# Layer 0 of a two-layer mixture-of-experts kernel: routing from logits, weight splits on another engine, dense products in another order

## The diff under test

Layer 0's top 2 and its one-hot rows are taken from the logits instead of from the softmax; the softmax of the two chosen values is worked out later, beside the combining weights. The splits of the first two slot experts' weights, and the clears of the hidden buffers, go from GpSimd to VectorE. The spreads of the combining weights are made expert by expert, the first behind the first turning of gathered rows, the second within the loop over slot experts. The slot experts' second down product runs over all 128 rows instead of 48 (the other rows hold zeros). The rests get their own buffers for split hidden values and one joint tile of combining weights. The dense chunk of the rests has its weights rounded ahead of the last rows' copy, its products are put around the first down products, and the dense down products go half by half.

```diff
@@ weights of the rests, buffers
+        rest_parts = w1_hi[:, DENSE_W:DENSE_W + HALF], w1_hi[:, 6 * DENSE_W:6 * DENSE_W + HALF]
+        def parts_of(c, s):
+            if c != ED:
+                return hid_hi[s], hid_lo[s]
+            return (q_hi[1][:, 0:HALF], q_lo[1][:, 0:HALF]) if s == 0 else rest_parts
+        def hid_place(n):
+            return {2 * ED - 1: 2 * ED, 2 * ED: 2 * ED - 1}.get(n, n)
@@ GpSimd
-            for q in range(2):
-                pool.wait_ge(q_whi, q + 1)
-                nc.gpsimd.tensor_tensor(q_lo[q][:, 0:Q_GU], q_raw[q][:, 0:Q_GU], q_hi[q][:, 0:Q_GU].bitcast(F32),
-                                        ALU.subtract).then_inc(q_wlo0, 1)
-            pool.wait_ge(s_x0t, 4)
-            for v in (*q_hA, *q_hC):
-                nc.gpsimd.memset(v, 0.0).then_inc(s_pad, 1)
@@ ScalarE
+            def comb_of_rests(e):
+                of = slice(e * REST_AT, (e + 1) * REST_AT)
+                act.wait_ge(s_sprS, 2 * e + 2)
+                A.activation(comb_b2[of], comb_b[e][of], ACT.Copy).then_inc(s_cb2, 1)
...
-                if q:
+                if q == 0:
+                    spread(1)
+                else:
                     q_rows(q - 1)
+                    if q <= ED:
+                        comb_of_rests(q - 1)
...
-            q_rows(ES - 1)
             _, hi, _ = w_of(ED)
...
-            for s in range(2):
+            q_rows(ES - 1)
+            for s in range(2):
+                silu_of(L0, 4 + s, s)
                 hid_high(L0, 2 + s, s)
-            for s in range(2):
-                silu_of(L0, 4 + s, s)
-            for s in range(2):
                 hid_high(L0, 4 + s, s)
@@ VectorE
-                for e in range(ED):
-                    of = slice(e * REST_AT, (e + 1) * REST_AT)
-                    ins = V.tensor_tensor(hid[s][of], prod[s][of], comb_b[e][of, half(s)], ALU.mult)
-                ins.then_inc(s_h, 1)
+                dve.wait_ge(s_cb2, ED)
+                V.tensor_tensor(hid[s][:], prod[s][:], comb_b2[:, half(s)], ALU.mult).then_inc(s_h, 1)
...
-            shift(logit_ps[:, 0:NT * E0].rearrange("p (t e) -> p t e", t=NT), E0).then_inc(s_rlg, 1)
-            softmax(E0, 1)
-            top(E0)
+            chain(V.tensor_copy(r_gate[:, :, 0:E0], logit_ps[:, 0:NT * E0].rearrange("p (t e) -> p t e", t=NT)))
+            for t in range(NT):
+                ins = V.max(r_top[:, t, :], r_gate[:, t, 0:E0])
+            chain(ins)
...
             product(L0, 2, 0, prod[2])
+            for q in range(2):
+                q_weights_low(q)
+            dve.wait_ge(s_x0t, 4)
+            for v in (*q_hA, *q_hC):
+                ins = V.memset(v, 0.0)
+            chain(ins)
+            product(L0, 3, 1, prod[3])
             q_turned_low(0)
-            product(L0, 3, 1, prod[3])
-            dve.wait_ge(s_pad, 4)
...
-            q_shared(ES // 2 - 1)
             raw, hi, lo = w_of(ED)
...
-            for s in range(2):
-                hid_low(2 + s, s)
+            q_shared(ES // 2 - 1)
             dve.wait_ge(s_cleared, 16)
             for s in range(2):
                 product(L0, 4 + s, s, prod[s])
                 weigh(ED, s)
-            for s in range(2):
+                hid_low(2 + s, s)
                 hid_low(4 + s, s)
@@ TensorE
-                    return T.matmul(ps, q_hC[b][rest, at:at + P], of[rest, H:2 * H], start=False, stop=stop)
+                    return T.matmul(ps, q_hC[b][:, at:at + P], of[:, H:2 * H], start=False, stop=stop)
...
-            gate_up(L0, 1, 1, 0)
-            comb_spread()
+            for s in range(2):
+                gate_up(L0, 1, 1, s)
             q_turn_in(0)
-            gate_up(L0, 1, 1, 1)
+            comb_spread(0)
             for q in range(ES):
                 q_gate_up(q)
                 if q + 1 < ES:
                     q_turn_in(q + 1)
-                if q:
+                if q == 0:
+                    comb_spread(1)
+                else:
                     q_down(q - 1)
             q_down(ES - 1)
+            pe.wait_ge(q_hid, 2 * ES)
+            gate_up(L0, ED, 0, 0)
             pe.wait_ge(q_o1, ES // 2)
             pe.wait_ge(q_o2, ES)
-            pe.wait_ge(q_hid, 2 * ES)
             for s in range(2):
                 down(L0, 0, 0, s, start=True)
-            for s in range(2):
-                gate_up(L0, ED, 0, s)
-            for c in range(1, ED + 1):
-                for s in range(2):
+            gate_up(L0, ED, 0, 1)
+            for s in range(2):
+                for c in range(1, ED + 1):
                     down(L0, c, c % 2, s)
             add_rows()
```

More of the change, by code:

```diff
@@ L154, in carve @@
             return parts_of
-        comb_b0, comb_b1, _, small = carve(w1_raw, [N, N, N, SM_SPLIT])
+        comb_b0, comb_b1, comb_b2, small = carve(w1_raw, [N, N, N, SM_SPLIT])
         wsel8, wblk, *prod, q_spare = carve(w1_raw1, [NT * S * SUBJ, NT * P] + [HALF] * 4 + [Q_DN])
@@ L318, in build @@
         s_x0t, s_x0c, s_x0 = sem("x0_rows_done"), sem("x0_rows_in_sbuf"), sem("x0_in_dram")
-        s_zero, s_cleared, s_pad = sem("zeros_ready"), sem("choice_rows_cleared"), sem("pads_ready")
+        s_zero, s_cleared, s_cb2 = sem("zeros_ready"), sem("choice_rows_cleared"), sem("comb_of_rests_ready")
         s_rkr, s_oh0, s_slot0 = sem("rank_read"), sem("slot0_onehots"), sem("slots0_done")
         q_get, q_put = sem("get0_ready"), sem("put0_ready")
-        q_whi, q_wlo0, q_wlo = sem("q_w_hi_ready"), sem("q_w_lo_first_ready"), sem("q_w_lo_ready")
+        q_whi, q_wlo = sem("q_w_hi_ready"), sem("q_w_lo_ready")
         q_turn, q_xh, q_xl = sem("q_turned"), sem("q_turned_hi"), sem("q_turned_lo")
@@ L473, in q_gate_up @@
                 if q >= 2:
-                    sp.wait_ge(q_wlo0 if q < 4 else q_wlo, q - 1 if q < 4 else q - 3)
+                    sp.wait_ge(q_wlo, q - 1)
                 sp.dma_start(q_raw[q % 2][:, 0:Q_GU], d["w0s"][q, :, 0:Q_GU]).then_inc(q_rw[q % 2], 16)
@@ L498, in _ @@
                 q_down(q)
-            sp.wait_ge(q_wlo, ES - 3)
+            sp.wait_ge(q_wlo, ES - 1)
             sp.dma_start(q_raw[0][:, 0:DENSE_W], d["w"][L0][ED]).then_inc(s_raw[0], 16)
@@ L672, in round_gate_up @@
                 act.wait_ge(s_raw[par], 8 * (c - par) + 16)
-                wait_pos(act, s_d if st == COND else s_u, 2 * c - 2)
+                if c == C0[COND]:
+                    act.wait_ge(s_d, hid_place(2 * c - 3) + 1)
+                else:
+                    wait_pos(act, s_d if st == COND else s_u, 2 * c - 2)
                 w = gu_cols(st)
@@ L698, in hid_high @@
                     act.wait_ge(s_prod, n + 1)
-                wait_pos(act, s_d, n - 1)
-                src = dense_hid(n, s) if st == L0 else hid[s]
-                A.activation(hid_hi[s][rows(tail)], src[rows(tail)], ACT.Copy).then_inc(s_hh, 1)
+                if st == L0 and n >= 2 * ED:
+                    act.wait_ge(q_gu, 3 * ES)
+                    act.wait_ge(q_dn2, ES - 2)
+                else:
+                    wait_pos(act, s_d, n - 1)
+                src, out = (dense_hid(n, s), parts_of(n // 2, s)[0]) if st == L0 else (hid[s], hid_hi[s])
+                A.activation(out[rows(tail)], src[rows(tail)], ACT.Copy).then_inc(s_hh, 1)
             def chunk_of(st, nxt=None):
@@ L728, in _ @@
             act.wait_ge(s_rlg, 1)
-            A.activation(r_ex[:, :, 0:E0], r_lg[:, :, 0:E0], ACT.Exp).then_inc(s_exp, 1)
+            A.activation(r_ex[:, :, 0:E0 + K0], r_lg[:, :, 0:E0 + K0], ACT.Exp).then_inc(s_exp, 1)
             for b in range(4):
@@ L769, in _, with spread @@
                 q_round(q)
-            for n in range(3):
-                silu_of(L0, n, n % 2)
-            for c in range(ED):
+            def spread(c):
                 for s in range(2):
                     act.wait_ge(s_sprd, 2 * c + s + 1)
-                    A.activation(comb_b[c][:, half(s)], Y[c][s][:], ACT.Copy).then_inc(s_sprS, 1)
+                    A.activation(comb_b[c][:, half(s)], Y[1][s][:], ACT.Copy).then_inc(s_sprS, 1)
+            def comb_of_rests(e):
+                of = slice(e * REST_AT, (e + 1) * REST_AT)
+                act.wait_ge(s_sprS, 2 * e + 2)
+                A.activation(comb_b2[of], comb_b[e][of], ACT.Copy).then_inc(s_cb2, 1)
+            for n in range(4):
+                silu_of(L0, n, n % 2)
             q_turned(0)
-            silu_of(L0, 3, 1)
+            spread(0)
             for q in range(ES):
@@ L793, in _ @@
                 A.activation(hi[:, w], q_raw[0][:, w], ACT.Copy).then_inc(rounded, 1)
-            for s in range(2):
-                hid_high(L0, 2 + s, s)
+            q_rows(ES - 1)
             for s in range(2):
                 silu_of(L0, 4 + s, s)
-            for s in range(2):
+                hid_high(L0, 2 + s, s)
                 hid_high(L0, 4 + s, s)
@@ L964, in act_low @@
                                         ALU.subtract).then_inc(s_actl, 1)
[L966 to L987, removed]
```

(64 more changed lines are left out.)

## The program it belongs to

```python
def _L0_ffn_ref(x, Wr, Wg, Wu, Wd):            # E = 8 experts, N = 1024 tokens, H = 256, I = 176
    logits = jnp.einsum('nh,eh->ne', xf, Wr)
    gate = jax.nn.softmax(logits, axis=-1)
    top2_val, top2_idx = jax.lax.top_k(gate, 2)
    ...
    rank = (jnp.cumsum(onehot, axis=0) * onehot).sum(-1)
    keep = rank <= cap                          # cap = 320
    w_assign = jnp.where(keep, flat_val, 0.0)
    comb = jnp.zeros((N, E), x.dtype).at[tok, flat_idx].add(w_assign)
    g = jax.nn.silu(jnp.einsum('nh,eih->eni', xf, Wg))
    u = jnp.einsum('nh,eih->eni', xf, Wu)
    out_e = jnp.einsum('eni,ehi->enh', g * u, Wd)
    y = jnp.einsum('ne,enh->nh', comb, out_e)

x = x + _L0_ffn_ref(_L0_cond_ref(x, itok, L0_cond_weights), ...)
x = x + _L1_ffn_ref(_L1_cond_ref(x, ...), ...)
```

## Where the time went without the edit

| what | value |
|---|---|
| median of 3 runs | 417.31 us (415.31 to 420.04) |
| time of the profiled execution | 417.54 us |
| its span in the profile | 415.2 us |
| PE busy | 388.9 us (94%) |
| DVE, ACT, POOL busy | 228.1, 145.8, 196.4 us |
| mean granted TensorE clock | 0.971 of full speed |
| chain that ended last, by engine | PE 78%, DVE 10%, DMA 4%, issue 3% |

### One profiled run, no edit

One profiled execution on the slowest core, in us unless ns is written; L12 is line 12 of the kernel. 1 busy time (PEld: TensorE's weight loads), 2 busy tenths in 40 slices (PEclk: granted clock), 3 DMA queues, 4 the chain that ended last, 5 costly groups with the idle time before them and its releaser, 6 DMA issues.

```text
span 415.2 us, 6198 instructions
## 1 busy us (share of the span) xinstructions
PE 388.9 (94%) x1984; PEld 322.3 (78%) x1984; DVE 228.1 (55%) x526; ACT 145.8 (35%) x302; POOL 196.4 (47%) x183
## 2 busy tenths in 40 slices
PE   1997989999989999999999999999999999899996
PEld 1885867656768888888886878888999997799785
DVE  6767256413884221221224986687666664666457
ACT  2451435313434434432433453634222222222240
POOL 3524755244412545434233211776777777754400
PEclk9978999995989999999999999999999999999999
DMA  6928425313552333311111116772333333421285
GB/s 225 334 68 312 126 83 183 107 51 113 186 178 88 128 126 128 122 58 74 39 38 38 39 64 173 177 209 80 101 113 97 109 103 100 105 90 53 77 319 188
DMA packets 21988, 51.89 MB, mean 125 GB/s; under 512 B 3862, under 2 KB 9494, under 8 KB 21654
## 3 DMA queue, kind: packets, MB, share of 16 engines
q1 hardware_dynamic: 16006, 35.24, 25.7%
q0 software_dynamic: 5952, 16.26, 12.9%
HBM read 38.12 MB, written 13.37 MB: 124 GB/s over the span
## 4 chain that ended last, share of the span: by engine, by line
PE 78%; DVE 10%; DMA 4%; issue 3%; POOL 2%; ACT 1%; SPq 1%; DVEq 0%; POOLq 0%; ACTq 0%
PE gu L1455 10%; PE gu L1456 10%; PE gu L1457 10%; PE y L1827 8%; PE y L1455 4%; PE y L1456 4%; PE y L1457 3%; PE gu L1811 3%; PE gu L1807 3%; PE gu L1808 3%; PE y L1559 3%; PE y L1558 3%; PE gu L1760 2%; PE gu L1819 2%; DMA w_raw<-y_k 2%
## 5 line engine op out<-in xcount | busy, mean ns | idle before, releaser
L565 POOL TENSOR_TENSOR w_lo<-w_raw,w_hi 128x768 fp32r<-128x768 f32 (+3 forms) x26 | 34.4, 1342 | 73.9 <-ACT w_hi L676 69.1
L650 POOL DMA_INDIRECT y_k<-w_raw,put x47 | 46.2, 983 | 24.9 <-DVE w_raw L1374 16.1
L1455 PE MATMUL gu<-act_hi,w_hi 128*128 128x512 f32 x132 | 53.5, 405 | 0.8 <-DVE hid L998 0.8
L1456 PE MATMUL gu<-act_lo,w_hi 128*128 128x512 f32 x132 | 52.3, 396 | 0.0
L998 DVE TENSOR_TENSOR hid<-silu,gu 128x512 f32<-128x512 f32 x24 | 16.5, 686 | 65.0 <-PE gu L1457 64.8
L1827 PE MATMUL y<-w_dn,t_hidT 88*128 x188 | 48.9, 383 | 0.6 <-DVE t_hidT L1381 0.6
L1457 PE MATMUL gu<-act_hi,w_lo 128*128 128x512 f32 x124 | 48.8, 394 | 0.0
L891 ACT ACTIVATE silu<-gu 128x176 f32<-128x176 f32 x47 | 14.9, 317 | 77.9 <-PE gu L1811 77.9
L1827 PEld LDWEIGHTS y<-w_dn,t_hidT 88*128 88x128 f32 x188 | 32.0, 189 | 3.8 <-issue 0.9
L701 ACT ACTIVATE hid_hi<-hid 128x512 fp32r<-128x512 f32 x26 | 16.4, 632 | 50.4 <-DVE hid L998 47.4
L1807 PE MATMUL gu<-w_hi,xgT 128*128 x94 | 34.1, 363 | 0.0
(11 more groups left out here) (300 smaller groups left out, 896.0 us busy)
## 6 DMA issues: line engine op xcount, KB each, us to landing
w_raw<-in_w_gu SPq DMA_DIRECT2D x16, 352.0 KB, 4.7
w_raw<-in_wc SPq DMA_DIRECT2D x8, 576.0 KB, 3.8
w_raw<-y_k SPq DMA_DIRECT2D x5, 512.0 KB, 6.2
w_hi_f<-in_w0s SPq DMA_DIRECT2D x6, 368.0 KB, 5.6
y_k<-hid SPq DMA_DIRECT2D x1, 2048.0 KB, 12.8
w_dn<-in_w_dn SPq DMA_DIRECT2D x1, 1936.0 KB
w_raw<-in_ws SPq DMA_DIRECT2D x5, 384.0 KB, 3.1
w_hi_f<-y_k SPq DMA_DIRECT2D x6, 256.0 KB, 4.5
```

What stands on the lines that cost most here:

```text
L565: nc.gpsimd.tensor_tensor(w_lo[par][:, w], w_raw[par][:, w], w_hi[par][:, w].bitcast(F32), ALU.subtract).then_inc(split, 1)
L650: nc.gpsimd.indirect_dma_start(d["y_k"], bass.IndirectOffsetOnAxis(ap=put[:, i:i + 1], axis=0), t_out[j], None).then_inc(s_y[j], 16)
L1455: T.matmul(out, w[0], x[0], start=start, stop=False)
L1456: T.matmul(out, w[0], x[1], start=False, stop=False)
```

## A guess before measuring

TensorE was taken to set the pace between 20 and 120 us, idle only at a few joints. Terms 4 + 6 + 1 + 2.5 = 13.5, less about 1.5 us of stalls, gave 12 us: 405 us, range 399 to 411.

## Timing with the edit

Faster: a run takes 3.9% less time than it did.

| | before | after |
|---|---|---|
| median | 417.63 us (414.31 to 420.56, 10 runs) | 401.68 us (397.89 to 405.12, 10 runs) |
| ratio | | 0.9608 (95% interval 0.9565 to 0.965) |
| span of the profiled execution | 415.2 us | 401.0 us |
| its mean granted TensorE clock | 0.971 | 0.987 |

A forecast was written before the change was run, and what follows sets the result against it.

The forecast's parts named there:

- The slot tables: 4 us: Layer 0's slot tables: splits and clears on VectorE bring them about 4 us earlier, so TensorE doesn't wait; 4 us counted.
- A new wait of 1 to 2 us for the gathered rows: Behind the earlier slot tables: TensorE newly waits 1 to 2 us for the first gathered rows, set against that gain.
- The softmax taken off the chain gives nothing: Routing ahead of the slot tables: no gain, as the ranks wait for TensorE's row products anyway.
- 128 rows: 6 us: Slot down products: all pairs cost 0.43 instead of up to 0.63 us, 1 us per expert, six experts, 6 us.
- The dense chunk's gate product fills the idle time: 1 us: Behind the last down product: weights are ready earlier, so the gate product fills 0.7 us idle; 1 us counted.
- the weighted sums come 2 to 3 us earlier: End of the layer: one product per rest and earlier splits bring eight weighted sums forward 2 to 3 us.
- Less about 1.5 us of new stalls: Slot expert rounds: VectorE's shorter rounds now hold gate products up, about 1.5 us taken off the gains.
- The feared side: Six shorter rounds: bound by ScalarE and VectorE, TensorE idles 2 to 3 us each at half clock; 423 us, slower 0.03.

## Review

### Why the prediction was right in its sum and wrong in several terms

The forecast was 405 us (399 to 411), and 401.68 us was measured: 15.9 us gained where 12 were forecast. The main cause is the slot experts' second down product over 128 instead of 48 rows. Alone, on the kernel before, it took the time from 417.94 to 405.4 us, 12.5 of the change's 16 us; taken out of the full change it took the time from 401.68 to 412.63 us. About 6.7 us of the 12.5 are shorter pairs of products, and about 5.5 us are half clock that went away. The second share isn't lost in every execution: the one execution of the kernel before with a mean granted clock of 0.988 took 412.57 us, and the one of the full change with 48 rows at 0.996 took 403.11 us. The other cause is the move of splits and clears from GpSimd to VectorE, worth 4.2 us on top. The new order and the routing from logits came out even.

- **"The slot tables: 4 us."** Right in its mechanism and size. With GpSimd's splits and clears moved to VectorE, the two slowed VectorE operations fell from 1.91 and 2.75 us to 0.33 and 0.17 us, and TensorE's wait of 2.88 us went away. Added to the 128 rows, the move took the time from 405.4 to 401.2 us. The Trainium skill, on the page SBUF — State Buffer, section Who interferes with whom, says that a VectorE instruction with two SBUF inputs contends with a GpSimd instruction that reads SBUF; the trace agrees (1.91 us beside GpSimd's subtractions, 0.33 us without).
- **"A new wait of 1 to 2 us for the gathered rows."** Too small for the full change, where it is 3.53 us; in the old order, with the splits moved and 128 rows, it is 2.13 us. In the full change TensorE comes out of this wait at half clock, and of 3.56 us gained at the slot tables 1.45 are left at the second slot expert's gate product.
- **"The softmax taken off the chain gives nothing."** The trace agrees: VectorE has the one-hot rows at 24.8 us and then idles 2.60 us until TensorE has ranked them, behind its row products. As no run had this part alone, its worth is only bounded: with the new order it is nothing that can be measured.
- **"128 rows: 6 us."** This step is the term that was mis-sized: it measured 12.5 us. The part that was counted, a pair of 0.43 instead of 0.63 us, came as forecast and a little larger: five down products in the loop got 5.66 us shorter, 1.1 us each. The step failed in taking the products' length for their only cost. With 48-row products TensorE ran at half clock from 91.6 to 101.5 us and again for the first 3.5 us of layer 1; with 128 rows alone it did neither. That is 1.5 of the 2.5 us gained in the last down product, 2.57 us between its end and layer 1, and 1.38 us in layer 1. Why the clock falls behind 48-row products stays open. The granted clock of 0.78 and 0.79 stood in the table of the kernel before, and was taken as given rather than as something that the change would lift. The Trainium skill, on the page TensorEngine Tiling (Array Packing), section Key Properties, says that changing the tiling mode drains TensorE. The trace is in line with it: with both products cut to the same 48 rows, and so without a change between them, pairs took 0.43 us again. That a 48-row product counts as another tiling mode is inferred from these 0.2 us.
- **"The dense chunk's gate product fills the idle time: 1 us", and "the weighted sums come 2 to 3 us earlier".** Both can be seen in the trace: TensorE doesn't idle behind the last down product any more, and the time from the start of that product to layer 1 is 2.14 us shorter than with the two other parts alone. Yet their worth in the total is nothing: with the 128 rows and the moved splits, but the old order, the kernel took 401.2 us against 401.68 us. What failed is counting a gain at the end of the layer without the price of the same reordering at its front: the dense product that used to stand behind the first turning of rows now stands ahead of it, the wait for these rows is 3.53 instead of 2.13 us, the clock falls to 0.66 over 8.5 us, and the last down product begins 2.62 us later. Moving the first spread into the wait for the rows gave nothing (402.92 us), as TensorE then waited 2.19 us for the split and fell to half clock behind it. That putting the dense product back would save these 2 us is argued from the traces and was not run; with the splits moved alone, where it stands at its old place, the clock fell over it all the same, behind a wait of 2.49 us.
- **"Less about 1.5 us of new stalls."** Right in kind, too large in size: in these rounds TensorE waits for VectorE once, 0.5 us, ahead of the gate product behind the second down product. The feared side, rounds bound by ScalarE and VectorE at 423 us, didn't come: with the rows alone the five rounds got 5.66 us shorter in full.

So the sum came near partly by luck: the 128 rows gave 6.5 us more than was counted, most of it through the clock, which no term held, and that outweighed the 3.5 us of the reordering, which were counted and not won.

### What to carry to other kernels

Where products over all rows alternate with products over a narrow band of rows, fill the band with zeros and run all of them over all rows: here that one line was worth 12.5 us, nearly half of it through the granted clock. When a profile shows a stretch at half clock, ask which products stand before it, and price the clock as part of what a change to them gives or takes. And when work is moved forward to fill one gap, look at what it covered where it stood.

### What the runs showed of the hardware

- A pair of fp32 products over 128 x 256 takes 0.43 us; with a change between 128 and 48 rows on the way it takes 0.63 us, and at half clock 1.15 us (0.85 us without the change).
- TensorE's clock fell to half during 48-row products that ran without a gap between them (6.5 us at 0.50 with both down products over 48 rows). A wait of 0.8 us stood ahead of them, but it stands there too in the kernels with 128-row down products, which stayed at full clock. No execution of a kernel with 128-row down products had a mean granted clock under 0.979; with 48-row ones executions went from 0.959 to 0.996. What precisely makes the clock fall in one execution and not in the next stays open.
- Two short VectorE operations of 0.33 and 0.17 us took 1.91 and 2.75 us while GpSimd split weights and cleared buffers, each ending with one of GpSimd's instructions.
